# Where the feed-forward weights of a fused cross-attention and feed-forward kernel are prepared

### What does this kernel compute?

```python
x = x + attention(layernorm(x), ctx, ctx, Wq, bq, Wk, bk, Wv, bv, Wo, bo)   # banded softmax
xq, s_in = quant_act_uint8(layernorm(x))          # scale: max over all of it / 255
w1q, w2q = (quant_weight_int8_perchannel(w) for w in (w1, w2))   # scale: max |row| / 127
h = relu(xq @ w1q.T + b1q)
hq, s_h = quant_act_uint8(h)
x = x + hq @ w2q.T + b2q
```

### What was edited?

The row maxima of w2 are read one 128-row block a batch in batches 0 to 3, from a copy in a buffer of 8 KB of each partition, half a block at a time. In batches 3 to 6 four tiles of w1 a batch come through the same 8 KB, and each is measured, rounded (one tile each at units 13, 15 and units 1, 3 of the next batch), widened and turned in a "T" use of the two ring banks, placed in the same unit. In the last batch the K and Q groups stand at later units, three of its output projections ("o") in units 13 to 15, and one after them; an O or o projection waits for the last part of the attention result only ahead of its last three matmuls. Four parts of w2 are prepared between attention and the first product, the other twelve within it. w1T and w2T change places in memory.

```diff
+    fill_last = {0: [("K", 2)], 5: [("Q", 2)], 8: [("K", 3)], 9: [("Q", 3)],
+                 13: [("o", 0)], 14: [("o", 1)], 15: [("o", 2)]}
...
-    ends = [("O", t) for t in range(1, TT)]
...
+    w2_halves_at = {(0, 12): (0, 0), (0, 14): (0, 1), (1, 12): (1, 0), (1, 14): (1, 1), (2, 12): (2, 0), (2, 14): (2, 1),
+                    (3, 6): (3, 0), (3, 8): (3, 1)}
+    W2_SCALES_AT = (3, 14)
+    W1_FROM = 3
+    def w1_table(*slots):
+        return {(W1_FROM + g + u // UN, u % UN): 4 * g + i for g in range(FT // 4) for i, u in enumerate(slots)}
+    w1_stats_at = {at: n - n % 4 + 2 * (n % 4) for at, n in w1_table(10, 12).items()}
+    w1_round_at = w1_table(13, 15, UN + 1, UN + 3)
+    w1_widen_at = w1_table(14, UN, UN + 2, UN + 4)
+    w1_turn_at = w1_table(15, UN + 1, UN + 3, UN + 5)
...
+    def main_uses(b, u):
+        return ((fill_first if b == 0 else fill_back).get(u, []) + (fill_last if b == B - 1 else fill).get(u, [])
+                + ([] if b == B - 1 else fill_next.get(u, []))
+                + ([("T", w1_turn_at[b, u])] if (b, u) in w1_turn_at else []))
...
+    ends = [("o", TT - 1)]
...
-        w1T = sb("w1T", [P, KT, F], BF16, WT_at["q"])
-        w1_nat = sb("w1_nat", [P, FT, D], F32, WT_at["k"])
+        w1T = sb("w1T", [P, KT, F], BF16, spare_at)
         w2_nat = sb("w2_nat", [P, KT, F], F32, xT_at)
-        w2T = sb("w2T", [P, FT, D], BF16, spare_at)
+        w2T = sb("w2T", [P, FT, D], BF16, WT_at["q"])
         x1_in_at = spare_at + FT * D * 2
         x1_in = sb("x1_in", [P, TT, D], F32, x1_in_at)
+        w1_nat = sb("w1_nat", [P, 4, D], F32, x1_in_at)
+        w2_rows = sb("w2_rows", [P, F], F32, x1_in_at)
+        at[0] = x1_in_at + TT * D * 4
+        w1_8 = sb("w1_8", [P, D], I8)
...
+        W2_PARTS, W2_AHEAD = KT * FT // 4, 4
...
+            def load_w2_rows(m):
+                if m > 0:
+                    sp.wait_ge(w2_halves, 2 * m)
+                sp.dma_start(w2_rows[:, :], w2[m * P:(m + 1) * P, :]).then_inc(w2_rows_in, 16)
...
+                if b < KT:
+                    load_w2_rows(b)
...
+                if W1_FROM <= b < W1_FROM + FT // 4:
+                    if b == W1_FROM:
+                        sp.wait_ge(w2_halves, 2 * KT)
+                    else:
+                        sp.wait_ge(w1_int8, 4 * (b - W1_FROM))
+                    load_w1(b - W1_FROM)
...
                 if last:
-                    sp.wait_ge(work_ready, number(ALL, b, ("K", KT - 1), first, last) + 1)
-                    load_w1(0)
-                    load_w1(1)
-                    sp.wait_ge(work_ready, number(ALL, b, ("Q", KT - 1), first, last) + 1)
+                    sp.wait_ge(w1_int8, FT)
+                    for t in range(TT):
+                        load_x1(0, t)
...
+                elif kind == "T":
+                    pe.wait_ge(w1_bf16, i + 1)
+                    for k in range(KT):
+                        tr = pe.transpose(bank.bitcast(BF16)[:, cut(k)], w1_b[:, cut(k)], ident_b[:, :])
...
-                    pe.wait_ge(attn_lo, b * UN + (UN - TT + i + 1))
                     three(bank, lambda c: pair(aT, every, c, cut(i)),
-                          lambda c: pair(W["o"], every, c, every), range(KT), work_ready)
+                          lambda c: pair(W["o"], every, c, every), range(KT), work_ready,
+                          lambda: pe.wait_ge(attn_lo, b * UN + (UN - TT + i + 1)))
...
-                    if last:
-                        for n in w1_tiles.get(u, ()):
-                            if n == 0:
-                                emptied(("Q", KT - 1), b, first, last)
-                            if n >= 2:
-                                pe.wait_ge(w1_placed, n - 1)
-                            turn_tile(wb, n % 2, turning_bank[n % 2], n, w1_bf16, w1_turned)
...
+            for use in ends:
+                emptied(ring_number[B, use] - RING)
+                work(use, work_bank[ring_place(B, use)], B - 1, 1, None)
+            for n in range(W2_AHEAD):
+                turn_w2(n)
+            pe.wait_ge(work_done, ALL_OTHERS)
+            pe.wait_ge(w2_placed, W2_AHEAD)
             for t in range(TT):
                 turn_x(t)
+            pe.wait_ge(w1_placed, FT)
...
-                    if f % 4 == 3 and n < KT:
-                        turn_w2(n * FT // 4 + f // 4)
+                    if f % 4 == 3 and W2_AHEAD + n * FT // 4 < W2_PARTS:
+                        turn_w2(W2_AHEAD + n * FT // 4 + f // 4)
...
+            def w1_widen(n):
+                act.wait_ge(w1_int8, n + 1)
+                if n > 0:
+                    act.wait_ge(w1_turned, n)
+                act.copy(w1_b[:, :], w1_8[:, :]).then_inc(w1_bf16, 1)
...
+            for n in range(W2_AHEAD):
+                w2_round(n)
+                if n > 0:
+                    w2_place(n - 1)
+            w2_place(W2_AHEAD - 1)
...
+            def w2_half(m, i):
+                dve.wait_ge(w2_rows_in, 16 * (m + 1))
+                dve.tensor_reduce(am2_halves[:, m, i:i + 1], w2_rows[:, i * (F // 2):(i + 1) * (F // 2)], AX.X, ALU.max,
+                                  apply_absolute_value=True).then_inc(w2_halves, 1)
+            def w2_scales():
+                dve.wait_ge(w2_halves, 2 * KT)
+                link(dve.tensor_reduce(am2[:, :], am2_halves[:, :, :], AX.X, ALU.max))
+                link(dve.tensor_scalar(s_w2[:, :], am2[:, :], Q_EPS, 1.0 / 127.0, ALU.max, ALU.mult))
+                dve.reciprocal(inv_w2[:, :], s_w2[:, :]).then_inc(w2_steps, 1)
+            def w1_stats(n):
+                two = slice(n, n + 2)
+                dve.wait_ge(w1_in, 16 * (n // 4 + 1))
+                link(dve.tensor_reduce(am1[:, two], w1_nat[:, n % 4:n % 4 + 2, :], AX.X, ALU.max, apply_absolute_value=True))
+                link(dve.tensor_scalar(s_w1[:, two], am1[:, two], Q_EPS, 1.0 / 127.0, ALU.max, ALU.mult))
+                link(dve.reciprocal(inv_w1[:, two], s_w1[:, two]))
+            def w1_round(n):
+                if n > 0:
+                    dve.wait_ge(w1_bf16, n)
+                dve.tensor_scalar(w1_8[:, :], w1_nat[:, n % 4, :], inv_w1[:, n:n + 1], None, ALU.mult).then_inc(w1_int8, 1)
...
+                    if last and u in (UN - 2, UN - 1):
+                        row_stats(u - (UN - 2), number(OTHERS, b, ("o", u - (UN - 2))))
+                    if (b, u) in w2_halves_at:
+                        w2_half(*w2_halves_at[b, u])
+                    if (b, u) == W2_SCALES_AT:
+                        w2_scales()
+                    if (b, u) in w1_stats_at:
+                        w1_stats(w1_stats_at[b, u])
+                    if (b, u) in w1_round_at:
+                        w1_round(w1_round_at[b, u])
...
-                    if n in (0, 1) and f == 10:
-                        w2_step(n + 2)
```

More of the change, by code:

```diff
@@ L96, in build, with small_uses, batch_uses @@
     fill_small = {5 + t: [("C", t)] for t in range(TT)} | {9 + t: [("X", t)] for t in range(TT)}
-    ends = [("O", t) for t in range(1, TT)]
[L99 to L107, removed]
+    w2_halves_at = {(0, 12): (0, 0), (0, 14): (0, 1), (1, 12): (1, 0), (1, 14): (1, 1), (2, 12): (2, 0), (2, 14): (2, 1),
[12 more added lines that the diff above has]
+                + ([("T", w1_turn_at[b, u])] if (b, u) in w1_turn_at else []))
+    def small_uses(b, u):
+        return [] if b == B - 1 else fill_small.get(u, [])
+    def batch_uses(b):
+        return [use for u in range(UN) for use in small_uses(b, u) + main_uses(b, u)]
     def is_back(u, use):
@@ L113, in is_next, with number, ring_place @@
         return use in fill_next.get(u, []) + fill_small.get(u, [])
-    ALL, SPLIT, GROUPS, OTHERS = "WCXKQVvO", "WCX", "KQ", "WCXVvO"
+    ends = [("o", TT - 1)]
+    ALL, SPLIT, GROUPS, OTHERS = "WCXKQVvOo", "WCX", "KQ", "WCXVvOo"
     RING = 2
     HALVES = (range(HG // 2), range(HG // 2, HG))
+    ring_uses = ([(None, use) for use in before_loop] + [(b, use) for b in range(B) for use in batch_uses(b)]
+                 + [(B, use) for use in ends])
+    ring_number = {pair: i for i, pair in enumerate(ring_uses)}
+    assert len(ring_number) == len(ring_uses)
     def count(uses, kinds):
         return len([use for use in uses if use[0][0] in kinds])
[L124 to L134, removed]
+    def number(kinds, b, use):
+        return len([1 for _, (kind, _) in ring_uses[:ring_number[b, use]] if kind[0] in kinds])
     BEFORE_GROUPS = count(before_loop, GROUPS)
     BEFORE_OTHERS = count(before_loop, OTHERS)
[L137 to L156, removed]
+    ALL_OTHERS = len([1 for _, (kind, _) in ring_uses if kind[0] in OTHERS])
+    def ring_place(b, use):
+        return (ring_number[b, use] - len(before_loop)) % RING
     with ExitStack() as stack:
@@ L230, in build @@
                  for n, where in (("k", spare_at), ("q", attn_at), ("v", attn_at + KT * D * 4), ("o", spare_at + KT * D * 4))}
-        w1T = sb("w1T", [P, KT, F], BF16, WT_at["q"])
-        w1_nat = sb("w1_nat", [P, FT, D], F32, WT_at["k"])
```

(188 more changed lines are left out.)

6 lines of the change are left out of this document (removed).

### What did one profiled run look like?

The page is one execution under the profiler, slowest core; times in us unless marked ns, Lnnn a source line. Parts: engine busy times, 40 slices in busy tenths (PEclk is TensorE's granted clock), DMA queues, the critical chain, the costliest instruction groups (busy, mean ns, idle before and its releaser), DMA issues.

```text
span 964.3 us, 19358 instructions
## 1 busy us (share of the span) xinstructions
PE 875.9 (91%) x6724; PEld 588.3 (61%) x6724; DVE 743.3 (77%) x2246; ACT 559.1 (58%) x1695; POOL 422.4 (44%) x491
## 2 busy tenths in 40 slices
PE   3789999999999999999999999855678999889996
PEld 3666777777777777777777777633534544334442
DVE  3556768777868778777877876778768888799997
ACT  2446565665666565665665665556157733279983
POOL 1135865865874875775776677434200000000000
PEclk9998999999999999999999999955779999899999
DMA  9300020120120220220220220170346665659973
GB/s 291 123 1 2 7 94 24 56 88 34 57 88 23 67 89 23 68 89 24 66 89 13 78 89 12 47 293 1 81 149 227 232 228 207 255 160 371 345 276 101
DMA packets 48465, 110.05 MB, mean 114 GB/s; under 512 B 7537, under 2 KB 7537, under 8 KB 47857
## 3 DMA queue, kind: packets, MB, share of 16 engines
q1 hardware_dynamic: 48368, 108.82, 33.0%
HBM read 73.67 MB, written 35.13 MB: 113 GB/s over the span
## 4 chain that ended last, share of the span: by engine, by line
PE 56%; issue 22%; DVE 14%; ACT 6%; POOL 1%; POOLq 0%; ACTq 0%; DVEq 0%
PE banks L656 25%; PE banks L888 10%; PE banks L736 6%; PE banks L747 6%; PE banks L766 5%; PE banks L693 3%; ACT probs L931 2%; DVE neg_max L1184 2%; DVE pT L1193 2%; DVE banks L1171 2%; DVE res_stats L1158 1%; ACT q_group L920 1%; DVE stats L1113 1%; DVE banks L1179 1%; ACT wb L952 1%
## 5 line engine op out<-in xcount | busy, mean ns | idle before, releaser
L602 POOL TENSOR_TENSOR pT<-pT,sides_T 128x512 f32<-128x512 f32 x128 | 165.5, 1293 | 157.8 <-ACT pT L941 156.0
L931 ACT ACTIVATE probs<-banks,neg_max 128x128 f32<-128x128 f32 x512 | 182.3, 373 | 26.4 <-DVE neg_max L1184 23.9
L611 POOL TENSOR_TENSOR probs<-probs,recip 128x512 f32<-128x512 f32 x128 | 133.0, 1048 | 73.2 <-DVE recip L1189 72.7
L1171 DVE COPY_PREDICATED banks<-below,banks 128x256 f32<-128x256 int32 x256 | 96.6, 424 | 82.7 <-issue 82.2
L941 ACT COPY pT<-banks 128x512 f32<-128x512 f32 x128 | 75.3, 588 | 125.7 <-PE banks L747 125.7
L861 PE MATMUL banks<-xqT,w1T 128*128 128x512 bf16 x512 | 120.4, 385 | 0.5 <-DVE xqT L1334 0.5
L888 PE MATMUL banks<-w2T,hq 128*128 128x512 bf16 x512 | 113.8, 385 | 7.0 <-DVE hq L1418 7.0
L766 PE MATMUL banks<-pT,v 128*32 128x128 f32 x2048 | 86.5, 287 | 23.7 <-DVE pT L1193 23.7
L931 ACT ACTIVATION_READ_ACCUMULATOR probs<-banks,neg_max 128x1 f32 x512 | 107.9, 211 | 0.0
L1184 DVE TENSOR_REDUCE neg_max<-banks 128x2 f32<-128x256 f32 x256 | 95.8, 417 | 0.0
L888 PEld LDWEIGHTS banks<-w2T,hq 128*128 128x128 bf16 x512 | 50.4, 99 | 70.1 <-issue 7.6
(11 more groups left out here) (159 smaller groups left out, 1908.6 us busy)
## 6 DMA issues: line engine op xcount, KB each, us to landing
h_groups<-ring SPq DMA_DIRECT2D x14, 768.0 KB, 3.8
c_nat<-in_ctx SPq DMA_DIRECT2D x8, 1024.0 KB, 7.7
x_rows<-res SPq DMA_DIRECT2D x32, 256.0 KB, 2.0
x_in<-x_rows SPq DMA_DIRECT2D x32, 256.0 KB, 4.0
x_res<-x_rows SPq DMA_DIRECT2D x32, 256.0 KB, 5.0
h_groups<-ring SPq DMA_DIRECT2D x14, 512.0 KB, 2.9
x_nat<-in_x SPq DMA_DIRECT2D x8, 768.0 KB, 5.5
res<-in_x SPq DMA_DIRECT2D x24, 256.0 KB, 3.2
```

Of the source, the lines that this page charges most:

```text
L602: pool.tensor_tensor(pT[:, 2, :].rearrange("p (h q) -> p h q", h=HG), pT[:, 0, :].rearrange("p (h q) -> p h q", h=HG), sides_T[:, 1, :].un ...
L611: pool.tensor_tensor(probs[:, r, :, :], probs[:, r, :, :], recip[:, r, :].unsqueeze(2).to_broadcast([P, HG, P]), ALU.mult).then_inc(probs_ ...
L931: last = act.activation(probs[:, r, h, :], score_bank[h][:, n * 2 * P:n * 2 * P + P], ACT.Exp, scale=-1.0, bias=neg_max[:, r, h:h + 1], ac ...
L1171: last = dve.copy_predicated(four[:, :, 0, :], below[:, :].bitcast(I32).unsqueeze(1).to_broadcast([P, 2, P]), four[:, :, 1, :])
```

### What were the times without the change?

| what | value |
|---|---|
| time, median of 3 runs | 967.52 us (966.44 to 969.27) |
| profiled execution, its own time | 966.05 us |
| its span | 964.3 us |
| TensorE (PE) busy | 875.9 us, 91% |
| VectorE (DVE) busy | 743.3 us, 77% |
| ScalarE (ACT) busy | 559.1 us, 58% |
| GpSimd (POOL) busy | 422.4 us, 44% |

### What did the forecast say?

TensorE was taken to bound the middle attention batches, while in the last batch engines wait on each other in turn. Terms -18 -7 -3 +6 gave about -22 us, so 945 us, range 934 to 956.

### What happened to the run time?

Faster: a run takes 2.5% less time than it did.

The kernel after takes 942.35 us (940.62 to 942.66, 4 runs), the kernel before 967.35 us (966.44 to 969.27, 4 runs): ratio 0.9748, 95% interval 0.973 to 0.9766, 25 us less. The profiled execution took 942.28 us, its span is 940.6 us.

The account below looks back on a forecast made before the run.

Parts of the forecast that it names:

- -18 in the last attention batch: Last attention batch: w1 work leaves nine units, 21 to perhaps 25 us, less 5 to 8 us given back; gains about 18.
- -7 on the way from it to the first feed-forward product: Between attention and first product: O products no longer stand in a row from 686 to 694.8, about 7 us less.
- -3 within that product: First feed-forward product: two w2 maxima of 2.2 us leave VectorE, 2 to 3 us less.
- +6 in the middle batches: Middle attention batches: 16 w1 turns on TensorE cost 4 us, in-order stalls from added VectorE work may cost 2 us.
- 2.35 us of w1 work: Each of nine last-batch units: widen, place, widen, turn stand in the chain for about 2.35 us, together 21 us.
- 5 to 8 us back: Last batch: output tiles in units and later K and Q groups return about 5 to 8 us, partly at low clock.
- the four early w2 parts fit beside it: Between attention and first product: the VectorE chain stays, and four early w2 parts should just fit beside it.
- in-order stalls: Middle batches: about 27 us of added VectorE work enters its slack, where stalls may cost 2 us.
- slack over a batch (15 us): Middle batches: VectorE's slack of 15 us a batch was to take about 27 us of added w2 and w1 work.
- The strongest other way: Attention: added work delays masks and exponentials 2 us in seven batches, last batch gains only 5 us: about 969 us; slower 0.04.

### Why was the prediction right?

The forecast was 945 us, 22 us less, for a sum of four terms: -18 in the last attention batch, -7 on the way from it to the first feed-forward product, -3 within that product, +6 in the middle batches. Measured was 942.35 us, 25 us less; the two profiles differ by 23.7 us, in the parts -20.6, -4.9, -4.7 and +7.0 (and -0.5 ahead of them).

**The main cause** is the one named: the preparation of w1 stood in the last batch as work that the engines handed to each other in turn. With that work left out of the kernel before (its loads, row maxima, roundings to int8, widenings to bf16, turns, which are transpositions on TensorE, and placings in w1T), and of the change itself only the exchange of w1T and w2T in memory, the last batch fell from 95.9 to 75.2 us, about what a middle batch takes (75.9 us; the forecast read 74), and the kernel from 965.17 us to 945.02 us (ratio 0.9784, 0.9764 to 0.9805). The granted clock was 0.50 in 20 us of that batch too (640 to 660), as it was in the kernel before, so the low clock was not what made the batch long. The granted clock in these rows has the two levels 0.50 and 1.00 of 2.4 GHz; where a stretch shows another number it is a mean over both. The Trainium skill ("TensorE: Matmul & The Clock Gate", Part 1, What's actually happening) also gives the array's clock two states, half and full rate; the trace agrees, with 1.00 in the middle batches and 0.50 in the empty units.

**The last batch, -18 forecast, -20.6 measured.** The forecast took 2.35 us of w1 work (widen, place, widen, turn) out of each of nine units, 21 us, raised that to 25 us for the maxima and roundings, and let the output tiles in units and the later K and Q groups give 5 to 8 us back. The work cost 20.7 us, so the 21 us look exact, but that is in part luck. Tiles of w1 are widened and turned in eight units, 7 to 14, and in the chain of waits of the kernel before the piece of 2.35 us stands in six of them, 14.1 us, with one of 1.3 us in unit 7. In the rest of the chain it is VectorE's row maxima (am) and roundings (w) of w1, 8.0 us with the scales between them:
```profile
622.90 1.19 DVE am L1216
...
628.04 1.54 DVE w L1210 x2
...
635.28 1.07 DVE w L1210 x2
...
664.38 2.31 DVE w L1210 x2
666.69 1.14 DVE am L1216
```
Together these are 23.4 us, so to think of the maxima and roundings was right, and 25 us too much by some 4 us. What was to be given back was also too much: three tiles of 2.76 us (12 matmuls at clock 1.00), put into the last three units, cost 0.5 us there (12.9 us against 12.4 us), since TensorE had stood idle in these units and its clock went up to 1.00 within the first tile; and with the K and Q groups put back at their early places the time was the same within its interval. The two errors largely cancelled.

**The way to the first product, -7 forecast, -4.9 measured.** Three output tiles stood there in a row for 8.4 us, and the forecast let 7 us of them go. The step that failed is that one tile is still issued behind the last unit and takes 3.0 us; the two that left are 5.5 us. The VectorE chain behind it, statistics and scale of x, is about as long as it was (12.3 us against 11.8 us), and the four early w2 parts fit beside it, as forecast: with none of them early the way took 15.0 us against 15.3 us.

**The first product, -3 forecast, -4.7 measured.** For the two w2 maxima the forecast was right: each took 2.28 us on VectorE and held the banks and the next x tile up, TensorE stood 1.27 us after each, and these 2.5 us are gone. The term was too small because it left out the four w2 parts that moved out of the product: with all of them back in it, it took 125.1 us in place of 123.8, 1.3 us. Another 0.9 us is not accounted for.

**The middle batches, +6 forecast, +7.0 measured.** These are batches 3 to 6, into which the w1 work was moved. The sum was near, its parts were the wrong way round. The turns on TensorE were to cost 4 us and in-order stalls 2 us. With the w1 row maxima left out, and the turns left in, the four batches fell from 310.6 to 306.0 us: 4.6 us are stalls, 2.4 us the rest, of which some 0.7 us lie where w2 is measured in batch 3 and at most 1.7 us are the turns. The forecast judged VectorE by its slack over a batch (15 us), but the maxima follow the v projection in VectorE's queue and hold the next unit's mask back, 1.0 us in one unit of each batch.

The strongest other way, to 969 us, wanted 2 us of delay in each of seven batches and a last batch at half clock that gains only 5 us. The first was nothing in batches 0 to 2 and 1.6 to 2.2 us in batches 3 to 6; the second did not come: without the w1 work the batch takes 75.2 us though 20 us of it ran at half clock.

The Trainium skill ("Perfetto Trace Analysis", Optimization Strategy) says that where the most contended engine changes over time, interleaving the regimes may help. This case agrees: about 21 us of w1 work out of the last batch, and the w2 maxima with it, cost 7.0 us in batches 3 to 6 and nothing that shows ahead of them.

### What carries over to other kernels?

In a stage whose engines wait for each other, added work cost nearly the sum of its steps, read from the chain of waits between two of its own pieces (23.4 us read, 20.7 us measured); count the steps unit by unit, since the same work does not stand in the chain in the same way in every unit. In a stage that one engine bounds, the work cost that engine's share of it and what it held up in another engine's queue, and here the second was the larger (1.7 us at most for turns on TensorE, 4.6 us for maxima on VectorE). Look at the slack of one unit, at the place where the work enters an in-order queue, not at the slack of the stage. Products moved into units in which TensorE stands idle can be nearly free: here three tiles cost 0.5 us, and the clock was back at 1.00 for what came next.

### What did the runs show of the hardware?

In three units that TensorE had left partly idle (busy 8.03 us of 14.4), the granted clock was 0.50 throughout. With three tiles of products in them it was 0.50 up to 661.4, within the first tile, and 1.00 from 662.2 on, while the units took only 0.5 us longer (12.9 us against 12.4 us). Where the tiles followed behind the units instead, their first matmuls started 0.43 us apart (clock 0.50, 1.2 GHz), and later in the same row 0.23 us apart.
